# A two-layer attention kernel: the output projection of a block's first two pairs of query tiles is due in the block's last quad

## The chip, the cores and the metric

The kernel runs on one core of a Trainium2 chip. The metric is the device time of one execution in microseconds (us); lower is better. Five engines work side by side and wait for one another through semaphores: PE (matrix multiply; PEld is its weight load), DVE (vector), ACT (scalar), POOL (GpSimd) and SP, which here only issues transfers. Each engine takes its instructions strictly in the order in which they were written, so an instruction that waits holds up all that stand behind it on its engine.

## The reference

Eight sequences of 1024 tokens with 256 features pass through two layers. What matters here:

```python
xn = _layernorm(x)
x = x + attention0(xn) + experts(xn)      # layer 0: causal, 16 heads of 16; best of 8 experts per token
xn = _layernorm(x)
x = x + attention1(xn) + ffn(xn)          # layer 1: not causal, scores weighted by a metric; GELU ffn
...
out = combined.transpose(0, 2, 1, 3).reshape(b, n, d)
return out @ out_W + out_b                # the output projection (layer 1: out @ Wo.T, then clip and a norm)
```

The output projection of a token needs all 16 heads of that token, and nothing of other tokens.

## The kernel before

**Blocks and quads.** A block is one layer of one sequence; the 16 blocks alternate: (layer 0, sequence 0), (0, 1), (1, 0), (0, 2), (1, 1), and so on to (1, 6), (1, 7). Odd blocks up to 13 are of layer 0, even ones from 2 on are of layer 1. The attention of a block goes in four quads of four heads, so there are 64 quads, n = 0 to 63; quad n belongs to block n // 4. In a quad the queries go in two halves of 512 (hq = 0, 1), and for each half the keys in tiles of 128. One key tile of one half is called a step here: four `score` matmuls (line 896), four exponentials on ACT (L1101), and the `product` with the values (L914). Layer 1 has 16 steps in a quad; layer 0, being causal, has 12, in part narrower. After the last step of a half, `heads` turns the result (L990 on PE, L1497 and L1500 on DVE) into `tok`, the normalized head outputs, four query tiles for each half.

**What runs beside it.** During quad n the row maxima of quad n+1 are found (`max`: L924 on PE, L1236 on DVE), joined (`max_join`, L1247), transposed, split into three bf16 parts on DVE (`max_turn`) and sent by SP into the query stack (L829, qstack<-mpart); the first score of quad n+1 waits for that transfer. The queries and keys of quad n+2 are projected, split by DVE and POOL, and sent by SP in twelve transfers of 128 KB (`stack`, L822 and L824). The experts' tiles, the metric and the ffn fill the rest.

**Finish, reload and norm.** When all four quads of a block are done, `finish_stages` does the output projection for four pairs of query tiles t = 0 to 3: `o_turn` (transposes, L1002; copy on ACT, L1154), `o_proj` (L1011 on PE; on DVE L1510 for layer 0, or L1518 to L1527 for layer 1), for layer 1 `o_x0` on POOL (L1710) and `o_add` on DVE (L1533), and `store` by SP (L848: into x_scratch after layer 0, into out after layer 1). Then comes `load`, the reload: the input of the next block goes into the buffer `acc` that this block's store has emptied (two such buffers, used in turn), and `norm_a`, its statistics, of which `ln_stats` (BN_STATS, L1268 on DVE) is the first:

```python
            if bi >= 2:                                     # sync_program, "load"
                sp.wait_ge(s[f"stored{bi % 2}"], 64 * (bi // 2))
...
            if t2 == 0:                                     # vector_program, "ln_stats"
                dve.wait_ge(s[f"x_in{bi % 2}"], 16 * (bi // 2 + 1))
```

So SP holds the reload until all four stores have landed, and DVE holds everything at the first BN_STATS until the reload has landed.

**What sets the order.** `stages()` puts due times (in quads) on lists of steps, and `Desk` goes through them with a cost table of its own and writes one order that all engines follow. A step is taken when what `needs` names is done by the desk's clock. `needs` has no entry for `ln_stats`, so the desk does not count the reload's landing ahead of it; it does not count either that SP issues strictly one after another. In the second quad of a layer 1 block followed by layer 0, `scatter` (POOL, eight indirect transfers of the routed tokens, L1685) is followed on SP by `tile_in`, which waits for them, and behind it stands the next quad's qstack<-mpart.

Of the kernel before, what the change touches and what calls it, by code (L numbers as in the profile page):

```python
# [21 lines left out]
NQ = H // QH  # L22
# [26 lines left out]
NBL = len(BLOCKS)  # L49
NP_ = NBL * NQ  # L50
# [97 lines left out]
def finish_stages(bi):  # L148
    out = []
    for t in range(4):  # L150
        out += [("o_turn", (bi, t)), ("o_proj", (bi, t))]
        if layer_of(bi) == 1:
            out += [("o_x0", (bi, t)), ("o_add", (bi, t))]
        out.append(("store", (bi, t)))
    return out
# [104 lines left out]
def needs(kind, args):  # L260

    a = args[0] if args else 0
    if kind == "score" and args[1:] == (0, 0, 0):
        return [("max_turn", (a,))]
    if kind == "product":
        n, hq, kt = args
# [16 lines left out]
    if kind == "qk":  # L283
        bi, quad = divmod(a, NQ)
# [29 lines left out]
    if kind == "tile_in":  # L314
        bi, j = args
# [4 lines left out]
    if kind == "expert":  # L320
        bi, j = args
# [19 lines left out]
    if kind == "gelu":  # L341
        return [("ffn1", (a, args[1], 3))]
    if kind == "o_turn":
        return [("heads", (NQ * a + 3, 1))] + ([("o_proj", (a, args[1] - 1))] if args[1] else [])
    if kind == "o_proj":
        out = [("o_turn", args)]
        if layer_of(a) == 0:
# [40 lines left out]
def spread(items, lo, hi):  # L388

    def length(kind, args):  # L390
        pe = PE_COST.get(kind, 0.0) * PIECES.get(kind, 1)
        return max([pe, 0.05] + [us for _, us in parts_of(kind, args)])
    total = sum(length(*x) for x in items) or 1.0
    out, at = [], 0.0
    for x in items:
        out.append((lo + (hi - lo) * at / total, x))
        at += length(*x)
    return out
# [126 lines left out]
def stages():  # L525
    second, first, ahead, chain, bulk, metric, tiles = [], [], [], [], [], [], []
    chain += spread([("load", (0,))] + norm_a(0) + [x for x in norm_b(0) if x[0] != "ln_bias"], -2.0, -1.7)
    ahead += spread(qk_stages(0), -1.7, -1.4)
    chain += spread([("load", (1,))] + router_stages(0)[:-1] + four("values", 0) + [("scatter", (0,)), ("ln_bias", (0,))], -1.3, -0.5)
    ahead += spread(qk_stages(1), -1.2, -0.5)  # L530
    first += spread(first_stages(0) + [("max_join", (0,)), ("max_turn", (0,))], -1.0, -0.1)
    for n in range(NP_):
        bi, q = divmod(n, NQ)
        nb = bi + 1
        more = nb < NBL
        pair = more and layer_of(bi) == 1 and layer_of(nb) == 1
        second += spread(second_stages(n), n, n + 1)
        if n + 1 < NP_:
            first += spread(first_stages(n + 1) + [("max_join", (n + 1,)), ("max_turn", (n + 1,))], n, n + M_END)
        if n + 2 < NP_:  # L540
            ahead += spread(qk_stages(n + 2), n, n + Q_END)
        links = []
        if q == 0:
            links = finish_stages(bi - 1) if bi else []
            links += ([("load", (nb,))] if bi else []) + norm_a(nb) if more else []
        if q == 1 and more:
            links = norm_b(nb) + (router_stages(nb) if layer_of(nb) == 0 else []) + four("values", nb)
        chain += spread(links, n + 0.05, n + 0.95)
        if more and layer_of(nb) == 1:
            if q == 1:  # L550
                metric += spread(metric_stages(nb), n + 0.4, n + 1.2)
            if nb == NBL - 2 and q >= 2:
                bulk += spread(ffn_stages(nb, q - 2), n + 0.2 * (3 - q), n + 1)
            elif q == 3:
                bulk += spread(ffn_stages(nb, 0), n, n + 1)
        if layer_of(bi) == 1:
            if pair:
                bulk += spread(ffn_stages(bi, 2) + ffn_stages(bi, 3), n, n + 1) if q == 0 else []
            elif q != 1:
                bulk += spread(ffn_stages(bi, max(q, 1)), n, n + (0.9 if q == 3 else 1))  # L560
        if bi <= 1:
            tiles += spread(expert_stages(bi, 4 * q, min(4 * q + 4, NTILE)), n, n + 1)
        elif layer_of(bi) == 0 and q <= 1:
            tiles += spread(expert_stages(bi, 8 + 4 * q, min(12 + 4 * q, NTILE)), n, n + 1)
        elif more and layer_of(nb) == 0 and q >= 2:
            tiles += spread(expert_stages(nb, 4 * (q - 2), 4 * (q - 1)), n + (0.25 if q == 2 else 0), n + 1)
        if q == 2 and layer_of(bi) == 0 and bi > 1 or q == 3 and bi <= 1:
            tiles += spread(combine_stages(bi), n + 0.3, n + 1)
    last = (NP_ - 1, 1, TT - 1)
    second += spread([("product", last), ("heads", last[:2])], NP_, NP_ + 0.1)  # L570
    chain += spread(finish_stages(NBL - 1), NP_, NP_ + 1)
    up, down = spread(up_stages(), 0.0, UP_END), spread(down_stages(), 0.0, DOWN_END)
    return Desk((second, first, ahead, chain, bulk, metric, tiles, up, down)).run()

# [301 lines left out]
def tensor_program(pe, c, o):  # L876
# [4 lines left out]
    for at, (kind, args, i, pieces) in enumerate(o.stages):  # L881
# [113 lines left out]
            pe.transpose(bank[0:QH * TT, 0:P], c.negmax[:], c.ident[:]).then_inc(s["pe_fill"], 1)  # L995
        elif kind == "o_turn":
            bi, t2 = args
            if t2 == 0:
                pe.wait_ge(s["dve_fill"], o.after("dve_fill", "heads", NQ * bi + NQ - 1, 1))
                pe.wait_ge(s["weights_rest"], 16 * REST_WEIGHTS)  # L1000
            for k in range(4):
                m = pe.transpose(bank[:, k * P:(k + 1) * P],  # L1002
# [803 lines left out]
```

## Time and profile before

| what | value |
|---|---|
| median of 3 runs | 4186.89 us (4177.78 to 4190.6) |
| the profiled execution: its own time, its span | 4192.43 us, 4190.5 us |
| busy in the span | PE 3928.0 us, DVE 2891.0, ACT 2368.9, POOL 762.4 |
| mean granted TensorE clock, of full speed | 0.968 |
| instructions | 60136 |

The span goes from the first to the last instruction of the profiled execution; the time has 1.9 us around it. Busy times of engines overlap. Matmuls are pipelined, so a busy PE is not PE at its peak.

### The profile page before, as it was taken

Reading aid. Unit: us, or ns where it says so; the run is one execution under the profiler, and the core shown is the slowest. Engines: PE = TensorE matmul, PEld = TensorE weight load, DVE = VectorE, ACT = ScalarE, POOL = GpSimd, SP = SyncE. Lnnn points to the kernel's source line nnn. Section 1 sums busy time; section 2 is a strip of 40 time slices with the busy share of each in tenths; the row PEclk is TensorE's granted clock in tenths of the full one; section 3 lists DMA queues with packets and bytes.
Section 4 is the critical chain, followed back from the end, with each engine's and each line's share of the span. In section 5 each row is a group of like instructions: output and inputs, shape, how many; then the busy total and the mean of one; then the engine's idle time right before and its main releaser. Section 6 shows DMA issues by size and latency. Waiting matters only on the chain.

```text
span 4190.5 us, 60136 instructions
## 1 busy us (share of the span) xinstructions
PE 3928.0 (94%) x21728; PEld 1881.6 (45%) x21728; DVE 2891.0 (69%) x6182; ACT 2368.9 (57%) x4441; POOL 762.4 (18%) x832
## 2 busy tenths in 40 slices
PE   6898999899999899998999989999899999999997
PEld 3444544345444454344544445434454444544442
DVE  5776487575776767766777658776587665776773
ACT  2564466454566546565565655656456564566665
POOL 2312211222110221102211022111321112111100
PEclk7998999999999999999999999999999999999999
DMA  6444231342332432333332432324232442211210
GB/s 177 81 76 92 54 63 33 73 90 56 60 46 65 84 47 38 52 72 78 43 51 44 79 70 36 51 58 81 57 43 41 78 85 50 34 34 21 34 19 11
DMA packets 159191, 247.00 MB, mean 59 GB/s; under 512 B 32176, under 2 KB 83632, under 8 KB 157616
## 3 DMA queue, kind: packets, MB, share of 16 engines
q1 hardware_dynamic: 152272, 225.60, 29.4%
q0 software_dynamic: 6144, 16.79, 1.4%
q8 instruction: 173, 2.83, 0.3%
q10 hardware_dynamic: 480, 0.79, 0.1%
q14 instruction: 122, 1.00, 0.1%
HBM read 96.01 MB, written 44.83 MB: 34 GB/s over the span
## 4 chain that ended last, share of the span: by engine, by line
PE 76%; issue 5%; ACT 5%; DMA 5%; DVE 4%; SPq 3%; POOL 2%; POOLq 0%; DVEq 0%; ACTq 0%
PE pv L914 17%; PE bank L896 15%; PE bank L924 13%; PE bank L1045 5%; PE bank L1035 5%; PE bank L982 4%; PE bank L1027 3%; PE bank L1011 2%; PE bank L1019 2%; PE bank L971 2%; ACT prob L1101 2%; DVE maxes L1236 2%; PE bank L944 1%; SPq L822 1%; PE bank L990 1%
## 5 line engine op out<-in xcount | busy, mean ns | idle before, releaser
L1101 ACT ACTIVATE prob<-bank 128x512 f32<-128x512 f32 (+3 forms) x3584 | 1851.6, 552 | 1334.3 <-PE bank L896 1319.9
L1236 DVE TENSOR_REDUCE maxes<-bank 128x1 f32<-128x512 f32 (+3 forms) x3584 | 2030.6, 624 | 503.4 <-PE bank L924 360.3
L896 PE MATMUL bank<-qstack,kstack 99*128 99x512 bf16 (+3 forms) x3584 | 1181.5, 364 | 70.4 <-DMA qstack<-mpart 35.2
L924 PE MATMUL bank<-kstack,qstack 96*128 96x512 bf16 (+3 forms) x3584 | 1046.7, 363 | 41.7 <-DVE maxes L1236 21.8
L914 PE MATMUL pv<-prob,values 128*17 128x512 f32 (+3 forms) x7168 | 880.8, 564 | 39.5 <-POOL prob L1645 19.0
L896 PEld LDWEIGHTS bank<-qstack,kstack 99*128 99x128 bf16 x3584 | 322.7, 98 | 909.3 <-ACT prob L1101 334.6
L924 PEld LDWEIGHTS bank<-kstack,qstack 96*128 96x128 bf16 x3584 | 346.0, 99 | 421.6 <-DVE maxes L1236 82.4
L1645 POOL TENSOR_SCALAR_AFFINE_SELECT prob<-prob 128x512 f32<-128x512 f32 x256 | 168.8, 660 | 811.0 <-ACT prob L1101 810.8
L914 PEld LDWEIGHTS pv<-prob,values 128*17 128x17 f32 x7168 | 119.3, 95 | 358.7 <-issue 180.6
L1045 PE MATMUL bank<-wcon,hid 128*128 128x256 f32 x1024 | 264.5, 386 | 4.5 <-ACT hid L1172 3.4
L1035 PE MATMUL bank<-normT,wexp 128*128 128x256 f32 x1024 | 264.9, 382 | 1.7 <-ACT prob L1101 1.5
L1659 POOL TENSOR_SCALAR part<-rest 128x512 bf16<-128x512 f32 x128 | 79.9, 624 | 918.8 <-DVE rest L1481 912.9
L927 PE MATMUL bank<-causal,ident_bf 128*128 128x128 bf16 x1024 | 222.1, 225 | 0.0
L1045 PEld LDWEIGHTS bank<-wcon,hid 128*128 128x128 f32 x1024 | 194.9, 193 | 52.2 <-issue 5.0
L1655 POOL TENSOR_TENSOR rest<-rest,part 128x512 f32<-128x512 f32 x64 | 76.7, 1199 | 753.7 <-DVE part L1488 753.7
L1035 PEld LDWEIGHTS bank<-normT,wexp 128*128 128x128 f32 x1024 | 189.1, 190 | 47.6 <-ACT prob L1101 7.4
L1661 POOL TENSOR_TENSOR part<-rest,part 128x512 bf16<-128x512 f32 x128 | 148.1, 1157 | 10.7
L982 PE MATMUL bank<-srcT,w0qk 128*128 128x512 f32 x256 | 140.4, 638 | 1.1 <-ACT srcT L1117 1.1
L971 PE MATMUL bank<-w_tile,xT_tile 128*128 128x256 f32 x480 | 131.2, 397 | 0.5 <-ACT prob L1101 0.5
L927 PEld LDWEIGHTS bank<-causal,ident_bf 128*128 128x128 bf16 x1024 | 102.5, 100 | 64.8 <-issue 4.6
L982 PE MATMUL bank<-srcT,w1qk 128*128 128x512 f32 x256 | 129.7, 599 | 0.4 <-DVE maxes L1236 0.2
L1019 PE MATMUL bank<-normT,wm 128*128 128x512 f32 x256 | 119.7, 596 | 0.0
(181 smaller groups left out, 3192.0 us busy)
## 6 DMA issues: line engine op xcount, KB each, us to landing
qstack<-part SPq DMA_DIRECT2D x384, 128.0 KB, 6.2
kstack<-part SPq DMA_DIRECT2D x378, 128.0 KB, 6.5
w_tile<-in_expert_w SPq DMA_DIRECT2D x120, 384.0 KB, 3.1
x_tile<-sorted_x SPq DMA_DIRECT2D x120, 128.0 KB, 3.2
sorted_y<-y_tile SPq DMA_DIRECT2D x120, 128.0 KB, 1.7
acc<-in_x SPq DMA_DIRECT2D x8, 1024.0 KB, 5.4
x_scratch<-acc SPq DMA_DIRECT2D x32, 256.0 KB, 2.1
acc<-x_scratch SPq DMA_DIRECT2D x8, 1024.0 KB, 4.8
```

Source lines behind the costliest of these rows:

```text
L896: pe.matmul(bank[:, c0:HALF], c.kstack[slot][0:SROWS + MROWS, j, kt * P:(kt + 1) * P], c.qstack[slot][0:SROWS + MROWS, j, hq * HALF + c0:( ...
L914: m = pe.matmul(c.pv[32 * j:32 * j + VC, c0:HALF], c.values[bi % 2][:, kt, QH * quad + j, :], c.prob[o.rank["score", (n, hq, kt, 3)] // QH ...
L924: m = pe.matmul(bank[:, 0:width], c.qstack[slot][0:SROWS, j, t * P:(t + 1) * P], c.kstack[slot][0:SROWS, j, half * HALF:half * HALF + widt ...
L927: m = pe.matmul(bank[:, width - P:width], c.ident_bf[:], c.causal[:], start=False, stop=True)
L971: m = pe.matmul(bank[:, 0:D], c.xT_tile[:, k, :], c.w_tile[:, k, :], start=(k == 0), stop=(k == KC - 1))
L982: m = pe.matmul(bank[:], c.wqk[L][:, i, quad, :], c.srcT[bi % 2][:, i, half * HALF:(half + 1) * HALF], start=(i == 0), stop=last)
L1019: m = pe.matmul(bank[:], c.wm1[:, i, mt * P:(mt + 1) * P], c.normT[:, i, half * HALF:(half + 1) * HALF], start=(i == 0), stop=last)
L1035: m = pe.matmul(bank[:, i * QUARTER:(i + 1) * QUARTER], c.wexp[:, k, (2 * hp + i) * P:(2 * hp + i + 1) * P], c.normT[:, k, q * QUARTER:(q ...
L1045: m = pe.matmul(bank[:, half * D:(half + 1) * D], c.ffn_hidden()[:, ht, half * P:(half + 1) * P], c.wcon[:, ht, :], start=(ht == 0), stop= ...
L1101: act.activation(c.prob[step_ % 2][:, j, c0:HALF], bank[:, c0:HALF], ACT.Exp, scale=SCALE).then_inc(s["act_exp"], 1)
L1236: dve.tensor_reduce(c.maxes[n % 2][:, half, j, t:t + 1], bank[:, 0:width], AX, ALU.max, negate=True).then_inc(s["dve_max"], 1)
L1645: pool.affine_select(out=view, in_=view, compare_op=ALU.is_ge, fill=0.0, base=0, pattern=[[0, QH], [1, P]], channel_multiplier=-1).then_in ...
```

## The change

Half of the finish (t = 0 and 1, which need only the first half of the queries) is due in the block's own last quad, from 0.6 to 0.95 of it; the other half stays at the head of the next block's first quad, where the reload and the statistics are spread behind it as before. `o_turn` of t = 0 and 1 now needs `heads` of the last quad's first half, and of t = 2 and 3 that of the second half; PE waits accordingly. No instruction is added or removed apart from one wait.

```diff
     if kind == "o_turn":
-        return [("heads", (NQ * a + 3, 1))] + ([("o_proj", (a, args[1] - 1))] if args[1] else [])
+        return [("heads", (NQ * a + 3, args[1] // 2))] + ([("o_proj", (a, args[1] - 1))] if args[1] else [])
...
         links = []
+        if q == 3:
+            chain += spread(finish_stages(bi)[:len(finish_stages(bi)) // 2], n + 0.6, n + 0.95)
         if q == 0:
-            links = finish_stages(bi - 1) if bi else []
+            links = finish_stages(bi - 1)[len(finish_stages(bi - 1)) // 2:] if bi else []
             links += ([("load", (nb,))] if bi else []) + norm_a(nb) if more else []
...
-    chain += spread(finish_stages(NBL - 1), NP_, NP_ + 1)
+    chain += spread(finish_stages(NBL - 1)[len(finish_stages(NBL - 1)) // 2:], NP_, NP_ + 1)
...
             bi, t2 = args
+            if t2 % 2 == 0:
+                pe.wait_ge(s["dve_fill"], o.after("dve_fill", "heads", NQ * bi + NQ - 1, t2 // 2))
             if t2 == 0:
-                pe.wait_ge(s["dve_fill"], o.after("dve_fill", "heads", NQ * bi + NQ - 1, 1))
                 pe.wait_ge(s["weights_rest"], 16 * REST_WEIGHTS)
```

How the desk's order moves is shown at three places. Line numbers of the changed kernel are 2 or 3 higher for the same instruction.

First, SP at the reload during block 9 (layer 0; quads 36 and 37), where out<-acc is the last store of block 8 and acc<-x_scratch the reload for block 10. Before:

```order
L822 DMA qstack<-part 16x4x1024
L824 DMA kstack<-part 16x4x1024
L848 DMA out<-acc 128x2x256
L866 DMA sorted_y<-y_tile 128x256
L856 TENSOR_LOAD tile_ex
L856 ISA x2
L860 ISA
L860 DMA w_tile<-in_expert_w 128x768
L862 DMA x_tile<-sorted_x 128x256
L840 DMA acc<-x_scratch 128x2048
```

Now, at the same place:

```order
L862 DMA w_tile<-in_expert_w 128x768
L864 DMA x_tile<-sorted_x 128x256
L850 DMA out<-acc 128x2x256
L831 DMA qstack<-mpart 1x32x128 x3
L842 DMA acc<-x_scratch 128x2048
L868 DMA sorted_y<-y_tile 128x256
L858 TENSOR_LOAD tile_ex
L858 ISA x2
L862 ISA
L862 DMA w_tile<-in_expert_w 128x768
L864 DMA x_tile<-sorted_x 128x256
L824 DMA qstack<-part 16x4x1024
```

The last store and the reload went from behind the twelve stack transfers of quad 39 to ahead of them, from the turn of quads 36 and 37 into the second half of quad 36.

Second, DVE in the first quad of block 8 (layer 1; quad 32), from an `o_proj` of block 7 (the acc<-bank,acc row of L1510) to the first BN_STATS of block 9. Before, from the last of four such rows:

```order
L1510 TENSOR_TENSOR acc<-bank,acc 128x512
L1236 TENSOR_REDUCE maxes<-bank 128x1 x6
L1497 RECIPROCAL recip<-bank 128x16
L1500 TENSOR_TENSOR tok<-bank,recip 128x4x64
L1236 TENSOR_REDUCE maxes<-bank 128x1 x4
L1469 TENSOR_TENSOR rest<-bank,metric 64x512
L1236 TENSOR_REDUCE maxes<-bank 128x1 x9
L1268 BN_STATS stats<-acc 128x6 x2
```

Now, from the first of the two that are left:

```order
L1513 TENSOR_TENSOR acc<-bank,acc 128x512
L1491 CAST part<-rest 128x512
L1239 TENSOR_REDUCE maxes<-bank 128x1 x4
L1513 TENSOR_TENSOR acc<-bank,acc 128x512
L1239 TENSOR_REDUCE maxes<-bank 128x1 x12
L1545 TENSOR_TENSOR hid<-bank,bexp 128x512
L1271 BN_STATS stats<-acc 128x6 x2
```

Between the last projection's add and BN_STATS stood 19 reductions, and now 12. The CAST is the one after which POOL finishes the parts of quad 34 and SP sends its twelve stack transfers; it now stands ahead of the last add, so the twelve go out ahead of the last store.

Third, DVE in the second quad of block 10 (layer 1; quad 41), from the expert numbers (tile_ex), after which the scatter starts, to the parts of the next quad's maxima. Before:

```order
L1445 CAST tile_ex<-moved 128x16
L1353 TENSOR_TENSOR values<-bank,b0v 128x32x16
L1236 TENSOR_REDUCE maxes<-bank 128x1 x3
L1481 SCALAR_TENSOR_TENSOR rest<-bank,b0qk,part 128x512
L1247 TENSOR_TENSOR negmax<-maxes 128x32
L1353 TENSOR_TENSOR values<-bank,b0v 128x32x16
L1256 CAST mpart<-bank 32x128
```

Now:

```order
L1448 CAST tile_ex<-moved 128x16
L1239 TENSOR_REDUCE maxes<-bank 128x1 x13
L1250 TENSOR_TENSOR negmax<-maxes 128x32
L1484 SCALAR_TENSOR_TENSOR rest<-bank,b0qk,part 128x512
L1356 TENSOR_TENSOR values<-bank,b0v 128x32x16 x2
L1259 CAST mpart<-bank 32x128
```

The routing, and with it the scatter, moved ahead of ten more reductions: two steps earlier. It moved in the same way for block 7 (quad 25), and not for blocks 9 and 13 (quads 33 and 49).

## Rows read from the trace of the kernel before

**Rows 1.** The page's first part: busy us (share of the span) and instructions of each engine.
```profile
PE 3928.0 (94%) x21728; PEld 1881.6 (45%) x21728; DVE 2891.0 (69%) x6182; ACT 2368.9 (57%) x4441; POOL 762.4 (18%) x832
```
**Rows 2.** Windows (quads 36, 37, 40, 63): length, busy us, PEclk, DMA share, GB/s.
```profile
2384.50:2432.50 48.00, 46.05 (x309) 24.58 (x306) 37.51 (x92) 26.65 (x61) 12.22 (x16) 1.00 0.45 90
2432.50:2514.40 81.90, 71.68 (x362) 36.69 (x361) 45.11 (x133) 40.17 (x83) 24.15 (x21) 0.94 0.31 66
2619.80:2687.60 67.80, 66.09 (x357) 30.32 (x356) 55.23 (x105) 44.19 (x76) 8.72 (x8) 1.00 0.30 56
4124.70:4165.90 41.20, 32.24 (x196) 7.40 (x194) 1.36 (x4) 33.04 (x65) 0.00 (x0) 1.00 0.00 1
```
**Rows 3.** Waits of PE over the whole span: us in total, times, longest.
```profile
PE bank L896 <- DMA qstack<-mpart: 35.2, 6, 7.9
PE bank L990 <- DVE maxes L1236: 28.9, 5, 6.2
PE bank L965 <- DMA x_tile<-sorted_x: 27.9, 10, 5.9
PE bank L896 <- DVE tok L1500: 4.5, 1, 4.5
```
**Rows 4.** Line L1268 (BN_STATS): what its engine sat idle for, us and times.
```profile
  DMA acc<-x_scratch: 54.5, 7
```
**Rows 5.** SP's timeline, quads 36 and 37: start, us, transfer issued.
```profile
2430.27 0.60 SPq L822 DMA_DIRECT2D qstack<-part  x1
...
2437.97 0.60 SPq L848 DMA_DIRECT2D out<-acc  x1
...
2446.42 0.32 SPq L840 DMA_DIRECT2D acc<-x_scratch  x1
```
**Rows 6.** Timeline of the same place, PE and DVE: in brackets the idle time before.
```profile
2448.09 0.41 PE L965 MATMUL bank<-ident,x_tile 128*128 128x128 f32 x2 [2.56 <-DMA x_tile<-sorted_x]
...
2451.34 2.71 DVE L1268 BATCH_NORM_STATS2 stats<-acc 128x6 f32<-128x256 f32 x8 [8.91 <-DMA acc<-x_scratch]
...
2454.69 1.11 PE L990 MATMUL bank<-ident,headsT 128*128 128x128 f32 x4 [6.19 <-DVE maxes L1236]
...
2455.74 1.91 PE L914 MATMUL pv<-prob,values 128*17 128x512 f32 x8
```
**Rows 7.** Windows, the stretch of low clock at that place (columns as in rows 2).
```profile
2449.00:2459.30 10.30, 4.61 (x16) 2.19 (x17) 5.74 (x23) 0.00 (x0) 1.64 (x1) 0.50 0.15 61
```
**Rows 8.** Transfers by kind, a store behind twelve stack transfers: count, KB, us to landing.
```profile
x_scratch<-acc SPq DMA_DIRECT2D x1, 256.0 KB, 7.8
```
**Rows 9.** The page's last part: transfers of the whole kernel, median us to landing.
```profile
acc<-in_x SPq DMA_DIRECT2D x8, 1024.0 KB, 5.4
x_scratch<-acc SPq DMA_DIRECT2D x32, 256.0 KB, 2.1
...
out<-acc SPq DMA_DIRECT2D x32, 256.0 KB, 2.4
```
**Rows 10.** Timeline at the end of quad 41: first scatter, mpart issue, the score it holds.
```profile
2743.90 1.09 POOL L1685 DMA_INDIRECT sorted_x<-tok,place  x1 [16.42 <-DVE tile_ex L1445]
...
2758.77 1.83 SPq L829 DMA_DIRECT2D qstack<-mpart  x3
...
2762.36 1.01 PE L896 MATMUL bank<-qstack,kstack 99*128 99x512 bf16 x2 [6.35 <-DMA qstack<-mpart]
```
**Rows 11.** The page's fifth part, the reductions: busy, mean ns of one, idle before.
```profile
L1236 DVE TENSOR_REDUCE maxes<-bank 128x1 f32<-128x512 f32 (+3 forms) x3584 | 2030.6, 624 | 503.4 <-PE bank L924 360.3
```
**Rows 12.** Timeline of quad 63 and of the finish of block 15.
```profile
4133.44 1.05 PE L914 MATMUL pv<-prob,values 128*17 128x512 f32 x8 [0.53 <-ACT prob L1101]
...
4176.29 0.69 DVE L1518 TENSOR_SCALAR moved<-bank 128x512 f32<-128x512 f32 x1
...
4180.16 1.96 PE L1011 MATMUL bank<-w1o,turned 128*128 128x256 f32 x8 [0.77 <-ACT turned L1154]
4180.19 0.69 DVE L1518 TENSOR_SCALAR moved<-bank 128x512 f32<-128x512 f32 x1
```

## The prediction

> **What bounds the kernel now.** First the busy shares: PE works 3928.0 of 4190.5 us, 94% of the span, and the next engine, DVE, 69% [rows 1]. PE is the bound; the change can pay only out of PE's idle time (4190.5 − 3928.0 = 262.5 us) and out of what PE loses at half clock (the mean granted clock is 0.968). No matmul is added or removed. So I looked, second, at what PE waits for [rows 3]. Three kinds bear on what is moved: `score` (L896) waits six times, 35.2 us, for the maxima's transfer (qstack<-mpart); the transposes of `heads` (L990) wait five times, 28.9 us, for DVE; once a score waits 4.5 us for DVE's `tok`. Third, what holds DVE there: at BN_STATS it sits idle for the reload 54.5 us, in seven places [rows 4]. All seven lie in layer 0 blocks; I looked at the one in quad 37.
>
> There SP issues twelve stack transfers from 2430.27 on, then the last store at 2437.97, and the reload only at 2446.42, since it must wait for the store to land [rows 5]. The store's landing thus takes 8.45 us behind the stack; as a kind, a store behind twelve stack transfers takes 7.8 [rows 8], against a median of 2.1 to 2.4 [rows 9]. BN_STATS starts at 2451.34, 4.92 us behind the reload's issue, after 8.91 us of idle DVE, and two rows of the norm take another 2.71 [rows 6]. PE idles 2.56 us for an expert tile (x_tile) and 6.19 for DVE. Behind that the granted clock is 0.50 (1.2 GHz) for 10.3 us in which PE is busy 4.61 us [rows 7]; the product takes 1.91 us there [rows 6] and 1.05 at full clock [rows 12]. So half of 4.61, 2.3 us, is lost again.
>
> **Term A: the reload's wait in layer 0 blocks.** The price before: 28.9 for L990, 4.5 for the score behind `tok` (block 3), five x_tile waits like the 2.56 one (12.8, an estimate from that row), together 46.2; six stretches of low clock at 2.3 make 13.8. Sum 60 us. Now the last store and the reload stand ahead of the stack transfers, in the second half of the block's first quad. What is left for the reload to wait for: a store at its free price, 2.4; the three mpart transfers between, 1.83 to issue [rows 10]; the reload, 4.9; together 9 to 10 us from the store's issue. DVE has work of its own between its add and BN_STATS: about a step and a half, in a quad of 48.0 us with 12 steps 6 us [rows 2]. It waits some 4 us. How much of this reaches PE I take from the place before: DVE was gone 8.91 + 2.71 us, and PE waited for it 6.19, so 5.4 us were cushion (banks that were filled or free already). 4 + 2.71 − 5.4 = 1.3 us, with some clock 2 for each of six places, 12 in all. The bounds are nothing (all covered) and 25 (no store lands under 4 us). **Gain 60 − 12 = 48 us (35 to 60).**
>
> **Term C: routing two steps earlier.** At the end of quad 41 the first scatter starts at 2743.90, and SP, held by the `tile_in` that waits for the scatter, issues mpart only at 2758.77; the score starts at 2762.36 after 6.35 us of idle PE [rows 10]. The chain takes 2762.36 − 2743.90 = 18.5 us and PE would be there after 12.1. The changed order brings the routing ahead of ten reductions, 10 × 0.624 = 6.2 us [rows 11]. In quads 25 and 41 the wait should end; 33 and 49 keep theirs, since nothing moves there. Two times 6.35 and 2 us of clock are **17 us (8 to 25)**; the low bound is that the scatter, earlier, shares the queue with other transfers and its chain grows by half of what is saved. The remaining two of the six waits (one of them of 7.9 us) are in the start-up, in quads 10 and 11; with half the finish gone there I expect about half of their 11: **4 us (−2 to 8).**
>
> **Term B: what layer 1 blocks pay.** In their first quad BN_STATS stood 19 reductions behind the last projection and now stands 12 behind it: before, none of these waited (all seven places of [rows 4] are in the other layer). In blocks 8 and 12 the last store now stands directly behind twelve stack transfers. From the CAST that starts them: about 3 us of POOL (an estimate: three instructions at its mean of 762.4/832 = 0.9 us [rows 1]), 7.7 to issue twelve [rows 5], 7.8 for the store's landing [rows 8], 5.4 for the reload [rows 9], together 24 us. DVE gets from that CAST to BN_STATS with sixteen reductions, four steps of 67.8/16 = 4.24 us [rows 2], 17 us. It waits 7 to 8; with the 2.71 of the norm and the 5.4 of cushion PE loses 5, and 2 of clock. Two blocks make 14. In blocks 6, 10 and 14 the store has no stack ahead of it and needs 2.4 + 5.4 = 8 us against 12 × 0.624 = 7.5 us of reductions and the work between them: 1.5 us each. **Cost 19 us.** The bounds are 6 (the stack drains during the four steps) and 40 (all blocks as 8 and 12).
>
> Of this term the Trainium skill, "DMA: Bandwidth & Descriptors", section "Rules for kernel authors", says to issue a transfer early, compute, and wait on its semaphore late. In these blocks the change goes the other way, since the wait moves close behind the issue. By that rule alone store and reload would lie open in all seven blocks, 7 × 7.5 = 52 us in place of 19 (an estimate by that page), and the gain would be 21. The trace agrees with the rule where DVE has no work between [rows 4], and the first rival below prices it.
>
> **Term D: the tail.** Behind the last product of block 15 all four pairs are finished one after the other; DVE sets the pace, 4180.19 − 4176.29 = 3.9 us a pair [rows 12]. Two pairs less are 7.8 us. They go into quad 63, where DVE is all but idle (1.36 us of 41.20) and PE has 0.53 us of idle before a product [rows 2, 12]. `o_proj` takes 1.96 us on PE; two of them with their transposes, against slots of 0.53, cost about 4. **Gain 4 us (0 to 7).** In the other blocks the moved half costs PE the same wherever it stands, since PE has no idle there to take it: quads 36 and 40 run at 46.05 of 48.00 and 66.09 of 67.80 [rows 2].
>
> **The sum.** 48 + 17 + 4 − 19 + 4 = 54 us. The profiled execution's own time is 4192.4, 5.5 above the median of the runs; 4192.4 − 54 = 4138.4, which stands against the median as 4186.9 − 54 = 4133.
>
> **Rivals.** *R1, the reload's wait opens in every layer 1 block.* For it: the store's landing varies from 2.4 to 8.45 us with what is ahead in the queues, and SP has other transfers in those quads. Against it: only blocks 8 and 12 have the stack directly ahead. Six places at 7 us are 42 in place of 19: gain 31, 4156. The rule of the Trainium skill named above is the far end of this case.
>
> *R4, everything covered.* DVE's own work covers the reload in the layer 0 blocks (A 60), only blocks 8 and 12 pay (14), the starting quads and the scatter give 21, the tail's moved half fits into idle slots (8): 60 + 21 − 14 + 8 = 75, 4112. For it: the free store's 2.4 us. Against: BN_STATS stands only a step and a half behind.
>
> *R2, the change doesn't do what it says in A.* The wait moves with the reload: store 2.4, mpart 1.83, reload 4.9 are 9 us, as long as the 8.91 of before, if DVE has nothing between; PE then idles as before. Then 17 + 4 − 19 + 4 = 6 us are left, 4181, within what a measurement can tell from no change (0.3%, 12.6 us). Against: DVE would have to reach BN_STATS a step and a half early, and no `heads` stands right behind the new place for PE to wait for.
>
> *R3, slower.* Store, stack and reload lie open in every layer 1 block. With nothing between, B would be 24 + 2.7 − 5.4 = 21 us a block. The other terms are 48 + 17 + 4 + 4 = 73, so from 73/7 = 10.4 us a block it turns to a loss, and from 12.2 it is slower by more than 0.3%; at 15 a block 7 × 15 − 73 = 32 slower, 4219. For it: DVE reaches BN_STATS earlier than before in all of these blocks. Against: five of them have no stack ahead of the store.
>
> **How the numbers follow.** The forecast (gain 40 to 68, 4119 to 4147) has 0.53: the wait in A is shown with its cause, and the new order takes the cause away. R1 0.15, R4 0.15, R2 0.10, R3 0.07. Faster by over 0.3% are the forecast, R1 and R4: 0.83; the same R2, 0.10; slower R3, 0.07. The range leaves R2 and R3 out, 0.17, and reaches from R4 with C at its upper bound (a gain of 75 + 8 = 83) to R1 with A and D at their lower ones (31 − 13 − 4 = 14): 4104 to 4173. The predicted time is the forecast's, 4133.
>
> **What would show it.** A: BN_STATS waits for acc<-x_scratch fall from 54.5 to about 25; L990 no longer waits for DVE; the stretches at 0.50 in the layer 0 blocks' second quads go, and the mean clock rises above 0.968. C: L896 waits for mpart four times in place of six, about 18 us. B: BN_STATS now waits for acc<-in_x or acc<-x_scratch in quads 32 and 48, 7 us each, and PE idles behind it 5 us; more than three such places would be R1, over 10 us in each R3. D: DVE's `moved` rows behind the last product are two groups fewer, and quad 63 is about 4 us longer than 41.2. If DVE still waits 9 us at the new place and PE idles with it, A fails and R2 holds; if the store's landing in the layer 1 blocks stays above 8 us, B is undersized.

## The result, and the profile after

The changed kernel takes 4165.82 us (median of 5 runs, 4158.11 to 4167.06) against 4186.89 before: a ratio of 0.9947, 95% interval 0.9932 to 0.9962. It is 21 us faster, in the direction and inside the range that were forecast, but by less than half of the 54 us of the sum. The profiled executions are 25.7 us apart (spans of 4190.5 and 4164.8 us); what follows accounts for these.

The page's first part, busy time of each engine (before: [rows 1]):

```profile
PE 3924.7 (94%) x21728; PEld 1877.4 (45%) x21728; DVE 2868.7 (69%) x6182; ACT 2365.4 (57%) x4441; POOL 757.1 (18%) x832
```

PE's idle time fell from 262.5 to 240.1 us, 22.4; the rest is clock and work. The longest waits of PE, in us, times and longest (before: [rows 3]):

```profile
PE bank L926 <- DVE maxes L1239: 34.9, 64, 6.8
PE bank L898 <- ACT prob L1104: 32.9, 52, 2.2
PE bank L898 <- DVE maxes L1239: 26.8, 10, 13.4
...
PE bank L898 <- DMA qstack<-mpart: 19.7, 4, 7.1
PE bank L967 <- DMA x_tile<-sorted_x: 18.1, 10, 6.1
```

The waits of `heads` (L990 before, L992 now) for DVE are gone, and the waits for mpart fell from six to four, as forecast. PE's waits for DVE's reductions grew, a score's to 26.8 us and a `max` matmul's to 34.9. Before, they were:

```profile
PE bank L924 <- DVE maxes L1236: 21.8, 56, 1.5
...
PE bank L896 <- DVE maxes L1236: 6.6, 7, 2.2
```

What holds DVE is seen at BN_STATS, which is L1271 now:

```profile
  DMA acc<-x_scratch: 33.0, 8
  DMA acc<-in_x: 30.9, 7
```

Before, a second row stood beside the 54.5 us of [rows 4]:

```profile
  DMA acc<-in_x: 11.5, 3
```

So DVE's wait for the reload hardly shrank: 63.9 us in 15 places (4.2 of them at the start of the kernel) in place of 66.0 in ten (4.6 at the start). In the first quads of blocks 3, 5, 7, 9, 11 and 13 (12, 20, 28, 36, 44, 52) the waits are 1.4, 3.3, 1.7, 4.1, 13.3 and 5.1 us; in quads 32 and 48 they are 9.0 and 9.1, and in the other first quads of layer 1 blocks at most 3.9 (quad 16, which waited 3.7 before).

Windows of quads 36, 37, 63, 32, 39 and 44 of the changed kernel, in this order (length, busy us by engine, PEclk, DMA share and GB/s; before: [rows 2] for the first three):

```profile
2353.40:2402.00 48.60, 44.28 (x292) 21.92 (x289) 38.41 (x102) 26.19 (x59) 11.82 (x15) 0.96 0.48 107
2402.00:2472.20 70.20, 68.87 (x358) 34.87 (x357) 38.16 (x107) 39.08 (x81) 19.89 (x17) 1.00 0.30 54
...
4102.70:4147.00 44.30, 36.74 (x220) 11.35 (x218) 7.05 (x20) 34.07 (x67) 1.40 (x2) 1.00 0.04 12
...
2073.40:2149.20 75.80, 67.45 (x345) 29.16 (x344) 53.02 (x102) 44.00 (x76) 9.48 (x10) 0.95 0.25 43
2526.50:2585.50 59.00, 54.87 (x288) 26.44 (x287) 45.19 (x81) 29.56 (x59) 13.78 (x17) 0.94 0.26 37
2854.20:2912.90 58.70, 41.69 (x278) 19.84 (x277) 36.11 (x93) 25.40 (x57) 10.24 (x14) 0.90 0.55 108
```

In quad 37 PE's idle time fell from 10.2 to 1.3 us, and its low clock went (81.90, 71.68 busy, 0.94 before; 70.20, 68.87, 1.00 now). But quad 44 idles 17.0 us, quad 32 idles 8.3, and quad 39, which the prediction did not name, 4.1. (A quad ends with ACT's copy behind its last product. Work also moves between quads, so lengths alone compare little.)

The timeline of quad 44 shows the largest of these, SP's issues and then what DVE and PE waited for:

```profile
2891.76 0.58 SPq L850 DMA_DIRECT2D out<-acc  x1
...
2893.88 0.34 SPq L862 DMA_DIRECT2D w_tile<-in_expert_w  x1
2894.26 0.43 SPq L864 DMA_DIRECT2D x_tile<-sorted_x  x1
2894.80 0.37 SPq L842 DMA_DIRECT2D acc<-x_scratch  x1
2897.09 0.61 SPq L824 DMA_DIRECT2D qstack<-part  x1
...
2907.74 2.71 DVE L1271 BATCH_NORM_STATS2 stats<-acc 128x6 f32<-128x256 f32 x8 [13.25 <-DMA acc<-x_scratch]
...
2911.10 0.61 PE L898 MATMUL bank<-qstack,kstack 99*128 99x512 bf16 x1 [13.38 <-DVE maxes L1239]
```

The reload is out 3 us behind the last store, as planned, but lands 12.9 us later, not 4.9: an expert's weights start 0.9 us ahead of it and the twelve stack transfers 2.3 us behind it. PE loses all of DVE's wait.

To sum places up, I call PE's idle time plus half of its busy time at granted clock 0.50 its loss, added up over the trace by quad:

| term of the prediction | forecast, us | found, us |
|---|---|---|
| A, the old place (second quads of blocks 3 to 13) | -60 | -65.5 |
| A, the new place (their first quads) | +12 | +34.6, of which quad 44 16.0 |
| B, first quads of layer 1 blocks | +19 | +15.0 (quads 32 and 48: 16.5; the other five -1.5) |
| C, quads 25 and 41 | -17 | -10.0 |
| start, quads 10 and 11 | -4 | -12.1 |
| D, quads 62, 63 and the tail | -4 | -4.0 |
| last quads of layer 0 blocks (7 to 55) | 0 | +14.2 |
| all other quads | 0 | -4.1 |
| sum | -54 | -31.9 |

PE's busy time, taken at full clock, is 6.2 us longer, which leaves the 25.7 of the spans; where these 6.2 are is open. The table compares one execution of each kernel, and the low clock differs between executions: the run with the due time alone (below), by its median within 0.1% of the kernel before, shows 78.0 us of loss to half clock in its trace against 92.2. A few us in a single row can be no more than this.

### The profile page after: what moved, and what is told of

Its sections match the earlier page's. It is cut to its first block, busy times and chain, and to the rows that moved or that the text cites. A ratio compares the mean times of both kernels' runs of the same rounds, so it can differ in the third digit from the quotient of the medians.

```text
span 4164.8 us, 60143 instructions
## 1 busy us (share of the span) xinstructions
PE 3924.7 (94%) x21728; PEld 1877.4 (45%) x21728; DVE 2868.7 (69%) x6182; ACT 2365.4 (57%) x4441; POOL 757.1 (18%) x832
## 4 chain that ended last, share of the span: by engine, by line
PE 75%; DMA 6%; DVE 5%; ACT 5%; SPq 4%; issue 4%; POOL 2%; POOLq 0%; DVEq 0%; ACTq 0%
PE pv L916 16%; PE bank L898 15%; PE bank L926 13%; PE bank L1048 5%; PE bank L1038 5%; PE bank L984 4%; PE bank L1030 3%; PE bank L1014 3%; PE bank L1022 2%; PE bank L973 2%; ACT prob L1104 2%; DVE maxes L1239 2%; PE bank L946 2%; DMA x_tile<-sorted_x 2%; SPq L824 1%
## 5 line engine op out<-in xcount | busy, mean ns | idle before, releaser
L926 PE MATMUL bank<-kstack,qstack 96*128 96x512 bf16 (+3 forms) x3584 | 1067.8, 365 | 56.1 <-DVE maxes L1239 34.9
L916 PE MATMUL pv<-prob,values 128*17 128x512 f32 (+3 forms) x7168 | 874.4, 560 | 34.9 <-POOL prob L1648 21.2
L1545 DVE TENSOR_TENSOR hid<-bank,bexp 128x512 f32<-128x512 f32 x128 | 87.8, 686 | 59.6 <-PE bank L1038 59.4
```

The lines of the kernel that those rows point to most:

```text
L916: m = pe.matmul(c.pv[32 * j:32 * j + VC, c0:HALF], c.values[bi % 2][:, kt, QH * quad + j, :], c.prob[o.rank["score", (n, hq, kt, 3)] // QH ...
L926: m = pe.matmul(bank[:, 0:width], c.qstack[slot][0:SROWS, j, t * P:(t + 1) * P], c.kstack[slot][0:SROWS, j, half * HALF:half * HALF + widt ...
```

## The experiments

All ratios are to the kernel before, run on the same chip; the changed kernel's is 0.9947. Each kernel rewrites only the order of steps. "Need" is the edit of `o_turn`'s entry in `needs` with PE's two waits, "due" the edit of `stages`.

| run | ratio, 95% interval | median, us |
|---|---|---|
| norm later in the changed kernel | 0.9983 (0.9975 to 0.9992) | 4182.69 |
| norm later in the kernel before | 1.0002 (0.9993 to 1.0010) | 4190.38 |
| need, and due for layer 0 only | 0.9972 (0.9961 to 0.9983) | 4178.21 |
| need, and due for layer 1 only (not the last block) | 0.9929 (0.9917 to 0.9942) | 4161.20 |
| need, and due for the last block only | 0.9951 (0.9937 to 0.9964) | 4172.55 |
| need alone | 0.9950 (0.9936 to 0.9964) | 4165.09 |
| due alone | 1.0009 (1.0000 to 1.0018) | 4189.72 |
| the changed kernel, quad 47's stack later | 0.9943 (0.9930 to 0.9957) | 4166.83 |
| layer 1 only, three stacks later | 0.9894 (0.9879 to 0.9909) | 4149.38 |
| the same, first tile_in later | 0.9875 (0.9857 to 0.9892) | 4139.22 |
| the same, reload ahead of the tile | 0.9853 (0.9835 to 0.9870) | 4122.91 |
| the changed kernel, first BN_STATS later in three places | 0.9904 (0.9889 to 0.9920) | 4148.40 |

**Which edit does it.** The first three runs on the parts of the change switch the due time on by a function early(bi), which is true for layer 0, for layer 1 without the last block, and for the last block:

```diff
-        if q == 3:
+        if q == 3 and early(bi):
             chain += spread(finish_stages(bi)[:len(finish_stages(bi)) // 2], n + 0.6, n + 0.95)
```

Layer 0: 

> Only the layer 0 blocks' finish is split (half of it in their own last quad); layer 1 blocks finish as before. Theory (this part of the change only pays: blocks 8 and 12 wait at BN_STATS, and the last quads of layer 0 blocks lose about 15 us in all to work that was pushed into them): slower than before by 10 to 30 us, 4197 to 4217, with term A's 54.5 us of waits still there. Rival (the losses in those last quads come from elsewhere): within 10 us of before plus the wait in quads 32 and 48, 4187 to 4200.

Layer 1: 

> Only the layer 1 blocks' finish is split, the last block's left as before. Theory (terms A and C belong to this part, and the costs in quads 32, 48 and the layer 0 blocks' last quads to the other): faster than the whole change by 15 to 30 us, 4136 to 4151. Rival (the gain needs both halves, since the last quads' losses come with the expert tiles that this part displaces): no better than the whole change, 4160 to 4175.

The last block: 

> Only the last block's finish is split; all blocks ahead of it finish as before. Theory (term D): two finishing chains of 3.9 us fewer behind the last product, quad 63 some 3 us longer: 3 to 5 us less, 4185 to 4188 beside 4190.7 for the kernel before on this chip. Rival (quad 63 has no room, so the half only moves): no difference.

All three expectations took a block without the due time to finish as before. That was wrong, since the need stayed in all of them. Layer 0 alone came out 12 us faster, not slower; the last block alone 18 us faster, not 4; layer 1 alone 8 us faster than the whole change by the ratios, with overlapping intervals, and not 15 to 30. So the two edits were run apart. Need alone:

```diff
-        return [("heads", (NQ * a + 3, 1))] + ([("o_proj", (a, args[1] - 1))] if args[1] else [])
+        return [("heads", (NQ * a + 3, args[1] // 2))] + ([("o_proj", (a, args[1] - 1))] if args[1] else [])
```

> Only the relaxed need and PE's two waits (o_turn of the first two pairs needs the first half of the block's queries); no due time is moved, the whole finish stays on the list of the next block's first quad. Theory (the need alone lets the desk take the first pairs early, as a step that fits while others wait, so that the run with only the tail split was this run with another last quad): within 6 us of that run's 4173, so 4167 to 4179, 12 to 23 us faster than before, with the last product followed by two finishing chains. Rival (the due times do it, and that run's gain has another source): within 6 us of before.

Due alone keeps the old entry of `needs` and the new lists:

> Only the due times: half the finish on the last quad's list, but o_turn still needs the heads of both halves. Theory (a step that is due and not allowed waits for its need, so nothing moves to the last quad): the tail has four finishing chains as before, the reload in layer 0 blocks stays where it was, and the median is within 8 us of before, 4182 to 4198, in part since the reload comes 7 reductions earlier in layer 1 blocks and BN_STATS waits there. Rival (the earlier due times alone bring the finish forward to where the heads are done, ahead of other steps): 10 us or more faster than before.

Both theories held; the median of the need alone is 2 us under the range given, at the ratio of the run that it was to match (0.9950 and 0.9951). PE's first `o_turn` of block 7 in the run with the need alone (quad 31 goes from 2049.68 to 2105.01 there), and in the run with the due time alone (quad 32 starts at 2101.33):

```profile
2078.03 0.60 PE L1009 MATMUL bank<-ident,tok 128*128 128x128 f32 x4
```

```profile
2107.07 0.60 PE L1005 MATMUL bank<-ident,tok 128*128 128x128 f32 x4
```

With the need alone, the desk takes the first pair in the middle of quad 31 although it is due later, and the kernel is as fast as with both edits (0.9950 against 0.9947). With the due time alone nothing goes ahead of the block's end. But the need alone makes its gain up otherwise. The reload moved in four of six layer 0 blocks, and quads 13 and 21 keep waits of 7.6 and 7.2 us. By the loss used above, A's two places give back 13.7 us in place of 30.9, the first quads of layer 1 blocks pay nothing (-2.0 in place of +15.0), and the last quads of layer 0 blocks cost 21.0 in place of 14.2. On top of the need, the due time for layer 1 seems to gain (0.9929 against 0.9950) and for layer 0 to cost (0.9972), in like measure; the intervals overlap, so this division is likely, not shown.

**Whether the wait at BN_STATS is the price.** In the changed kernel, and in the kernel before, the norm's steps are taken out of the desk's order and put back nine (seven) `max` steps later, no further than the first `ln_apply`:

```diff
-        self.stages, self.bank, self.bank_before = desk.order, desk.bank, desk.bank_before
+        self.stages, self.bank, self.bank_before = moved_steps(desk.order), desk.bank, desk.bank_before
...
+        norm = [x for x in order if x[0] in ("ln_stats", "ln_var", "ln_rstd") and x[1][0] == bi]
...
+        while left and k < stop:
+            left -= order[k][0] == "max"
+            k += 1
+        order[k:k] = norm
```

> The changed kernel, with the norm's three steps (BN_STATS, BN_AGGR and the root on POOL) put nine reductions later in the order, some 9 us; nothing else moves. Theory (the gain that is missing went into DVE's wait at the new BN_STATS, 63.9 us in 15 places of the changed kernel): the waits fall to about 12 us, most of what is left in quad 44, whose wait was 13.25; PE's extra loss in the first quads of the blocks (about 35 us in layer 0 blocks, 16 us in blocks 8 and 12) falls by 30 to 45; median 4120 to 4136. Rival (what holds PE in these quads is the moved work itself, the half finish and the expert tiles that it displaces): the waits fall, PE's idle goes to other waits, and the median stays within 8 us of 4166.

> The kernel before, with the same three steps seven reductions later in the layer 0 blocks alone, where BN_STATS waited 54.5 us; the finish is not split. Theory (term A was the wait and nothing else): the waits fall to about 10 us, the 28.9 us of L990 behind DVE go, and the median is 4135 to 4155, at least as good as the whole change. Rival (BN_STATS only passes the wait on, since the root and ln_apply stand close behind it): DVE waits as long at the next step, and the gain is under 12 us, 4175 or more.

Both theories failed. In the first, the four BN_STATS steps, spread out in layer 1 blocks, also became one lump. The waits did fall, to 13.6 us (9 without the start), and the kernel became 15 us slower than the changed one. Its quads 44 and 45:

```profile
2875.11:2920.21 45.10, 41.18 (x281) 19.76 (x279) 33.63 (x78) 25.43 (x58) 10.24 (x14) 1.00 0.47 95
2920.21:3003.70 83.49, 73.18 (x380) 38.23 (x379) 44.28 (x132) 40.61 (x83) 20.65 (x18) 0.94 0.32 61
```

Quad 44 idles 3.9 us in place of 17.0, but quad 45 now 10.3 in place of 0.5 (72.60 us with 72.08 busy in the changed kernel). The reload landed 13.3 us behind its issue there. BN_STATS, now in quad 45, still waits 6.1 of them, and PE waits in two places behind it:

```profile
2933.51 0.40 PE L944 MATMUL bank<-kstack,qstack 96*128 96x256 bf16 x1 [8.23 <-DVE maxes L1257]
...
2935.81 0.45 PE L954 MATMUL bank<-ident,tok 128*128 128x128 f32 x1 [1.58 <-DVE tok L1307]
```

Elsewhere the moved norm brought waits of its own. In quad 21 (and in quad 6, 4.1 us) its root on POOL waits for DVE and holds up the mask of the next `product`:

```profile
1413.05 1.65 POOL L1685 TENSOR_TENSOR rstd<-rstd,power 128x8 f32<-128x8 f32 x1 [5.38 <-DVE rstd L1298]
1414.66 0.64 POOL L1666 TENSOR_SCALAR_AFFINE_SELECT prob<-prob 128x512 f32<-128x512 f32 x1
...
1415.35 1.91 PE L934 MATMUL pv<-prob,values 128*17 128x512 f32 x8 [4.47 <-POOL prob L1666]
```

So waits were handed on to other places; PE's loss over the span is 12.8 us above the changed kernel's. In the kernel before the waits of DVE went (of 54.5 us, none in the moved places), and so did the 28.9 us of L990, but the time stayed. Quad 37 of that run, and its two stretches of low clock:

```profile
2431.13:2512.35 81.22, 74.11 (x362) 37.48 (x361) 45.28 (x133) 40.39 (x82) 24.14 (x21) 0.94 0.31 66
```

```profile
2447.80:2451.20 3.40, 3.40 (x13) 1.46 (x6) 0.51 (x3) 0.00 (x0) 0.00 (x0) 0.50 0.39 161
2458.00:2464.80 6.80, 6.04 (x23) 2.81 (x24) 5.89 (x13) 2.41 (x5) 4.01 (x2) 0.50 0.00 0
```

Idle fell from 10.2 to 7.1 us, and busy time at half clock rose from 4.6 [rows 7] to 9.4: what the wait gave back, the clock took. In the six quads of this kind (13 to 53) together, idle fell by 13.2 us and the loss to half clock rose by 11.0. The last experiment therefore moved a wait where nothing stands close behind it:

```diff
+    for bi in (5, 9, 13):
+        x = next(x for x in order if x[:2] == ("ln_stats", (bi, 0)))
+        order.remove(x)
+        k = next(k for k, y in enumerate(order) if y[:2] == ("ln_stats", (bi, 1)))
+        order.insert(k, x)
```

> The changed kernel; in quads 16, 32 and 48 alone the first of the four BN_STATS steps stands sixteen reductions later, directly ahead of the second, which already stood there; the rest of the norm keeps its place, so nothing is pushed against ln_apply as in the first run. Theory (term B is the wait, and where nothing stands close behind the norm, PE gets it back): the waits of 3.9, 9.0 and 9.1 us go, the loss of 16.5 us in quads 32 and 48 falls to under 4, and the median is 11 to 16 us lower than the changed kernel's, at a ratio to before of 0.991 to 0.992. Rival (as in the first run, what is saved comes back elsewhere): within 5 us of the changed kernel, ratio 0.9935 or more.

The theory held, by a little more than the 11 to 16 us forecast: 18 us less than the changed kernel by the ratios, and the waits for acc<-in_x fell from 30.9 to 9.2 us. Quads 32 and 48 of that run have 1.7 us of idle and full clock (quad 32 before this edit: 8.3 and 0.95):

```profile
2072.24:2139.48 67.24, 65.59 (x345) 28.52 (x344) 52.58 (x102) 43.84 (x75) 9.45 (x10) 1.00 0.28 48
3090.54:3157.78 67.24, 65.58 (x345) 28.51 (x344) 52.57 (x102) 43.84 (x75) 9.45 (x10) 1.00 0.29 48
```

**Why the reload landed late.** Twelve stack transfers go behind the second expert tile that follows, first in quad 44 of the changed kernel, then in the layer 1 run's quads 36, 44 and 52, which all have the pattern of quad 44:

```diff
+    for n, bi in STACKS:
+        x = next(x for x in order if x[:2] == ("stack", (n,)))
+        order.remove(x)
+        k = next(k for k, y in enumerate(order) if y[:2] == ("tile_in", (bi, 11)))
+        order.insert(k + 1, x)
...
+STACKS = ((39, 9), (47, 11), (55, 13))
```

For quad 44 of the changed kernel alone, STACKS is ((47, 11),).

> The changed kernel, in which SP issues the twelve stack transfers of quad 47 two expert tiles later in quad 44, instead of directly behind the reload; the rest of the order is untouched. Theory (the reload in quad 44 landed in 12.9 us and not in 4.9 because the twelve transfers behind it use the same DMA engines): it lands in 5 to 6 us, BN_STATS waits some 5 us instead of 13.25, quad 44's loss of 16 us falls to about 5, and the median is 8 to 13 us lower, 4153 to 4158. Rival (the expert's weights issued just ahead of the reload delay it, 384 KB and 128 KB, or PE loses the time elsewhere): landing stays above 9 us, or the median stays within 4 us of 4166.

> The run with only the layer 1 blocks' finish split, and the same move of the twelve stack transfers in its three places of this kind (quads 36, 44 and 52, where the reload landed in 12.3, 12.8 and 11.7 us and PE idled 12.7, 13.4 and 12.3 us). Theory: three landings near 5 us, BN_STATS' waits of 12.6, 13.3 and 12.2 fall to some 4, PE's idle there to about 3 each, 25 to 32 us less than 4161: 4129 to 4137. Rival (what is taken away at one wait comes back at the next or as low clock): less than 12 us, 4149 or more.

Theory and rival each had a part. In quad 44 of the changed kernel the landing went from 12.9 to 7.9 us, DVE's wait from 13.3 to 8.3 and the loss from 16.0 to 11.0; in the kernel's time 5 us are too few to be told. In the layer 1 run the three windows are 13.2 us shorter together and the ratio fell by 0.0035, 15 us. The remaining 3 us of landing are left to the run after the next. The scatter comes first; the first `tile_in` of a layer 0 block goes behind the next `max_turn`:

```diff
+    for bi in L0_BLOCKS[2:]:
+        x = next(x for x in order if x[:2] == ("tile_in", (bi, 0)))
...
+        k = next(k for k in range(at, len(order)) if order[k][0] == "max_turn")
+        order.insert(k + 1, x)
```

> The run before this one in the list, and in all layer 1 blocks' second quads the first tile_in, which makes SP wait for the scatter, stands behind the next quad's mpart transfer instead of ahead of it. Theory (term C's rest: L896 still waits for mpart five times, 15.0 us, 6.8 and 7.4 of them in quads 10 and 17): the waits go, 10 to 18 us less than the run before, clock included. Rival (the first expert tile then comes later and PE waits for x_tile in the same measure): within 5 us of it.

The ratio fell by 0.0019, 8 us, a little under the forecast. The two intervals overlap, so by time alone this step is not clear of noise; in the traces quads 10 and 17 lost 8.8 and 9.4 us less, and quads 11 and 18 took 4.6 and 4.2 back.

Then the reload goes directly behind the last store, ahead of the expert tile:

```diff
+    for bi in (10, 12, 14):
+        x = next(x for x in order if x[:2] == ("load", (bi,)))
+        order.remove(x)
+        k = next(k for k, y in enumerate(order) if y[:2] == ("store", (bi - 2, 3)))
+        order.insert(k + 1, x)
```

> The fastest run so far (only layer 1 blocks split, twelve stack transfers and the first tile_in moved back on SP), and in quads 36, 44 and 52 the reload issued directly behind the last store, ahead of the expert tile's weights and rows (384 and 128 KB). Theory (with the stack gone the reload there still took 7.4 to 8.1 us and not 4.9, since the tile's transfers start 0.5 us ahead of it): it lands in 5 to 6 us, BN_STATS' waits of 8.2, 8.4 and 8.2 fall to 4 to 6, PE's loss of about 31 us in these quads to 20 to 26, 5 to 11 us less: 4128 to 4134. Rival (SP then waits for the store ahead of the tile's transfers, which come later, and PE waits for x_tile): no better than 4139.

Quad 44 of the layer 1 run, with three stacks later, and with the reload ahead of the tile as well; PE does the same work in all three:

```profile
2853.09:2911.82 58.73, 41.72 (x278) 19.84 (x277) 36.12 (x93) 25.41 (x58) 10.26 (x14) 0.90 0.61 106
```

```profile
2859.18:2912.89 53.71, 41.70 (x278) 19.83 (x277) 36.11 (x93) 25.43 (x58) 10.26 (x14) 0.93 0.41 88
```

```profile
2835.94:2886.86 50.92, 41.71 (x278) 19.84 (x277) 36.12 (x93) 25.41 (x57) 10.26 (x14) 0.95 0.43 93
```

The reload now lands in 5.1 us there. The theory held: the gain of this step is 0.0022 of the time, 9 us. These intervals overlap too, but the loss in quads 36, 44 and 52 fell by the same 9 us, 8.8. The sum of these edits is a kernel of 4122.91 us, 1.5% faster than before and the fastest that was run.

## Why the prediction was right and wrong

**Right.** PE's waits are where the time is, and the old place of the reload cost what term A said (65.5 against 60; the five x_tile waits, 12.8 by estimate, sum to 16). Term B was found in the two blocks named, at the size named: DVE waits of 9.0 and 9.1 us against 7 to 8, 16.5 us of loss against 14. In quad 32 the store landed 8.4 us behind the stack (7.8 in the sum) and the reload in 5.2 (5.4); the last experiment shows the wait to be the cause. Term D is right in its size: three rows of the tail

```profile
4154.51 0.69 DVE L1521 TENSOR_SCALAR moved<-bank 128x512 f32<-128x512 f32 x1 [5.48 <-PE bank L1014]
...
4158.41 0.69 DVE L1521 TENSOR_SCALAR moved<-bank 128x512 f32<-128x512 f32 x1
...
4161.51 0.69 DVE L1536 TENSOR_TENSOR acc<-moved,acc 128x512 f32<-128x512 f32 x1 [0.81 <-POOL moved L1713]
```

show two finishing chains of 3.9 us (before: [rows 12], four), and quad 63 is 3.1 us longer, 4 by forecast.

From the sum's 54 us to the 25.7 of the spans 28.3 are missing: 22.6 in A's new place, 14.2 in the last quads of layer 0 blocks and the 6.2 of PE's busy time, while the other rows of the table together give 14.7 more than forecast.

**Wrong, first: the new place in term A was sized at 12 us and cost 34.6.** Two things failed in it. The cushion of 5.4 us, taken from one place in quad 37, was smaller at the new places: with waits of 3.3, 4.1 and 5.1 us, PE idled 3.1, 2.9 and 3.9 (quads 20, 36, 52), that is 2.7 + wait - idle = 2.9, 3.9 and 3.9. And behind each of these idles the clock fell, for 1.7 to 3.3 us more of loss. Then the reload's landing was taken from a place where nothing else was on the way, 4.9 us; in quad 44 it was 12.9. The upper bound of 25 was under it as well: it had no term for what SP issues behind the reload.

**Wrong, second: "the moved half costs PE the same wherever it stands".** It does as work, but the order around it changes. The last quads of layer 0 blocks lost 14.2 us, 7.0 of it in quad 39:

```profile
2532.27 0.58 ACT L1141 COPY rest<-bank 64x512 f32<-64x512 f32 x1 [4.76 <-POOL part L1664]
...
2533.29 0.34 PE L898 MATMUL bank<-qstack,kstack 99*128 99x384 bf16 x1 [2.24 <-ACT prob L1104]
```

ACT waits 4.76 us for POOL's parts of a query projection, of which the new order has two in this half of the quad, where before there was one, and holds the exponentials behind it; PE idles 2.24 us, and 6.6 us of its work later in the quad runs at half clock. The runs with the need and without layer 1's due times (need alone, last block alone, layer 0 alone) have two such projections at that place in quads 31, 39 and 47, an ACT wait of 4.7 to 4.8 us, and in each 5.4 to 7.4 us more loss than before. In quads 31 and 47 of the changed kernel both moved pairs stand beside one projection; they lose 2.75 each. The layer 1 run has one moved pair and one projection in each of the three quads and loses 0.9. So most of quad 39's loss goes with the order that the desk happened to find; what the second pair itself costs there is not shown.

**Wrong in its parts, right in the sum:** term C gave 10, not 17, in quads 25 and 41. The two waits for mpart (7.8 and 6.35 us) went, as the term said, but smaller ones came, so that idle fell by 5.7 and 4.2, and the clock there stayed low for as long as before (3.4 us of loss in each quad before and after). The start gave 12, not 4, and not by the waits that the term named, which were 8.5 us and not 11: the one in quad 10 went from 7.95 to 7.05, and the other, 0.5 us, lies in quad 2 and stayed. The gain is in quad 11, where 5.3 us of idle, 3.4 of them a wait for kstack<-part, and 5.8 of loss to the low clock went. That the two come to 22 us, 21 by forecast, is luck.

**And the readings of the change.** The prediction was made from the changed order, and so its places held. The title and the first expectations took the due time for the edit that moves the finish; without the need it moves nothing ahead, and the need alone moves the finish and four of the six reloads. In term B, that no layer 1 block's first quad waited before is wrong for quad 16 (3.7 us).

Of the rivals none came as written. The wait opened at 7 us or more in two layer 1 blocks, at 1.2 to 3.3 in three, and not at 7 in six (R1), the change did move the reload (not R2), and no block paid over 10 us (R3; 9.8 in quad 48). The measured gain is the 21 us that the prediction worked out from the rule of the Trainium skill, "DMA: Bandwidth & Descriptors", section "Rules for kernel authors" (issue early, wait late), but not for its reason: it set 52 us in seven layer 1 blocks, and the loss there was 15.0. The rule itself is borne out by the last experiment, where the wait put sixteen reductions later, in three places, gained 18 us; the first two, whose waits came back elsewhere or as low clock, show that it says nothing of what stands behind the wait.

## What to carry to other kernels

Where a planner writes the order, find out which edit moves the steps (what a step may follow, or when it is due) by planning with each alone, before giving either a price. A wait is priced by what stands behind it on its engine, and taking it away pays only where the next dependent step is far behind: look at the neighbours on both sides, on the other engines and in the transfer queue too. When a large transfer is awaited at once, give it the queue alone: here reorderings of SP's transfers, with no engine's work changed, took the ratio from 0.9929 to 0.9853, 0.0019 of it by freeing a small transfer from a wait ahead of it.

## What the runs showed that I had not expected

- A transfer of 1 MB landed in 4.9 us alone, in 7.9 with 512 KB issued just ahead of it, and in 12.9 with twelve transfers of 128 KB issued 2.3 us behind it as well, all by SP. By the Trainium skill, "DMA: Bandwidth & Descriptors", section "Queues, rings and completion order", each DMA engine consumes the descriptors of a queue in ring order, but a later one may finish its write before an earlier one. From the order alone I had taken that what is issued later costs an earlier transfer nothing. That inference was wrong here: later issues cost it 5 us. Two windows of quad 44 in the changed kernel, ahead of the reload's landing, show how:

```profile
2898.00:2901.00 3.00, 0.00 (x0) 0.00 (x0) 0.00 (x0) 0.00 (x0) 0.14 (x1) 1.00 0.97 237
2901.00:2904.00 3.00, 0.00 (x0) 0.00 (x0) 0.00 (x0) 0.00 (x0) 0.00 (x0) 0.56 1.04 137
```

The DMA engines are busy all the time and move 137 GB/s in place of 237. In the packets of the trace, one of the reload's 8 KB takes on average 0.6 to 1.1 us from 2900 to 2906, among the stack's 2 KB packets, and 0.31 at the end of the same reload in the layer 1 run with the stacks later.
- Idle time and clock trade against each other. In the kernel before with the norm later, in the six quads where it was moved, PE's idle fell by 13.2 us and its loss to half clock rose by 11.0 (over the span by 10.5, 262.5 to 252.0, and 14.9, 92.2 to 107.1). One long wait left PE idle for half of the time in which the granted clock was 0.50 (4.6 us busy of 10.3, [rows 7]); several short ones left it working at 0.50 (9.4 of 10.2).
